# Statistics stage of an audio tower: diagonals on ScalarE, deviations all on VectorE, maxima by pairs

## The chip, the cores and the metric

The kernel runs on one core of a Trainium2 chip, in one launch. The metric is the device time of an execution in microseconds (us); the runs before the change took 1762.98 to 1764.51 us, with a median of 1764.41 us over three. A core has a matrix engine (TensorE, PE in the rows), a vector engine (VectorE, DVE), a scalar engine (ScalarE, ACT), a general engine (GpSimd, POOL) and a queue engine (SyncE, SP) that issues the DMA transfers. Each engine works through its own list of instructions in order, and the lists are tied together by semaphores that the kernel counts by hand.

## The reference

The whole program is a tokeniser followed by two attention blocks and two mixtures of experts. The change touches only the first part of the tokeniser: for each of 2048 blocks of 16 rows of 256 numbers, the weighted mean, the weighted variance and the plain maximum over the 16 rows.

```python
blocks = x.reshape(B, n_blocks, 16, 256)              # 128*16 = 2048 blocks in all
w = jnp.einsum('bnkd,do->bnko', blocks, w_proj_w)[..., 0] + w_proj_b[0]
w = jax.nn.softmax(w, axis=-1)                        # over the 16 rows of a block
wmean = jnp.einsum('bnk,bnkd->bnd', w, blocks)
diff = blocks - wmean[:, :, None, :]
wvar = jnp.einsum('bnk,bnkd->bnd', w, diff * diff)
wstd = jnp.sqrt(wvar + VAR_EPS)
bmax = blocks.max(axis=2)
stats = jnp.concatenate([wmean, wstd, bmax], axis=-1) # then projected, normalised, ...
```

## The kernel before

`stage_statistics` (line 256) handles 128 blocks at a time, one block to a partition, so there are 16 tiles (`NT`), and a tile of `x` is 128 partitions by 16 rows by 256 numbers, 2 MB. There are four buffers of `x` and of `diag` (`XB = 4`) and two of everything small. The order of the work is written by hand, engine by engine; `over` writes out the first tiles and turns the rest into a loop of four tiles.

For tile a the work goes so:

- SP loads `x` (L308), as soon as the variance of tile a-4 is done.
- VectorE (`head`) multiplies each of the 16 rows by the projection and sums it (L364, a custom instruction and the read of its accumulator for each row), adds the bias (L368), takes the negated maximum of the 16 logits (L370), then half of the block maximum (`maximum`, L355, a reduction that walks down the rows for 128 columns). By then ScalarE has the exponentials (L398); VectorE makes the weights (L375, L376) and takes the other half of the maximum (L355). After the head of tile a it subtracts the mean from rows 0 to 9 of tile a-1 (L384, `DB = 10`).
- GpSimd (`spread`) turns the 16 weights into 16 diagonal matrices (L327, one instruction of 2048 elements), then subtracts the mean from rows 10 to 15 of tile a-1 (L338).
- TensorE forms the mean by 16 matmuls with the diagonals (L433), and, after the squares, the variance of tile a-1 by 16 more (L441). A matmul of this 4-byte type shows as two records.
- ScalarE copies the mean out of PSUM twice (L405, L406), squares the deviations in place (L409, 4096 elements) and copies the variance of the tile before (L413).

The next stage, `stage_projection`, starts behind a barrier; its first instruction on ScalarE is L496.

Of the kernel before, what the change touches and what calls it, by code (L numbers as in the profile page):

```python
# [14 lines left out]
P = 128  # L15
# [240 lines left out]
def stage_statistics(K, stats, later):  # L256
# [7 lines left out]
    DB = 10  # L264
    with ExitStack() as ctx:
# [5 lines left out]
        prod = sb("prod", [P, BLK, D])  # L271
        logit = sb("logit", [P, 2, BLK])
# [21 lines left out]
        diff2_ready = K.sem("t_diff2_ready")  # L294
# [19 lines left out]
        def _(pool):  # L314
# [7 lines left out]
            pool.wait_ge(ident_steps, 2)  # L322

            def spread(a):
                pool.wait_ge(w_ready, a.t + 1)
                wait(pool, var_ready, a.t - XB + 1)
                pool.tensor_tensor(out=diag[:, a.k, :].rearrange("p (k m) -> p k m", k=BLK),  # L327
                                   in0=K.ident[:, :].rearrange("p (a m) -> p a m", a=1).broadcast_to([P, BLK, P]),
                                   in1=w[:, a.b, :].rearrange("p (k a) -> p k a", a=1).broadcast_to([P, BLK, P]),
                                   op=ALU.mult).then_inc(diag_ready, 1)  # L330

            def deviations(a):

                pool.wait_ge(mean_copied, a.t + 1)
                pool.wait_ge(max_ready, a.t * 2 + 2)
                K.hold(pool)
                rows = x[:, a.k, DB * D:BLK * D].rearrange("p (k d) -> p k d", d=D)
                pool.tensor_tensor(out=rows, in0=rows, in1=mean[:, a.b, :].rearrange("p (a d) -> p a d", a=1).broadcast_to([P, BLK - DB, D]),  # L338
                                   op=ALU.subtract).then_inc(diff2_ready, 1)

            def step(a):
                spread(a)
                deviations(a.at(-1))
            spread(tile(0, XB))
            over(pool, 1, NT, step, per=XB)
            deviations(tile(NT - 1, XB))

        @block.vector
        def _(dve):
# [3 lines left out]
            def maximum(a, half):  # L353
                W = D // 2
                dve.tensor_reduce(out=stats[:, ds(a.t * 3 * D + 2 * D + half * W, W)],  # L355
                                  in_=x[:, a.k, :].rearrange("p (k d) -> p d k", k=BLK)[:, half * W:(half + 1) * W, :],
                                  axis=AX, op=ALU.max).then_inc(max_ready, 1)

            def head(a):

                chain.start(a.t * 3)
                dve.wait_ge(x_loaded[a.k], a.turn * 16 + 16)
                for k in range(BLK):
                    last = dve.tensor_tensor_reduce(out=prod[:, k, :], in0=x[:, a.k, k * D:(k + 1) * D], in1=wproj[:, :],  # L364
                                                    scale=1.0, scalar=0.0, op0=ALU.mult, op1=ALU.add,
                                                    accum_out=logit[:, a.b, k:k + 1])
# [5 lines left out]
                maximum(a, 0)  # L372
# [5 lines left out]
                maximum(a, 1)  # L378

            def deviations(a):  # L380
                dve.wait_ge(mean_copied, a.t + 1)
                dve.wait_ge(max_ready, a.t * 2 + 2)
                rows = x[:, a.k, 0:DB * D].rearrange("p (k d) -> p k d", d=D)
                dve.tensor_tensor(out=rows, in0=rows, in1=mean[:, a.b, :].rearrange("p (a d) -> p a d", a=1).broadcast_to([P, DB, D]),  # L384
# [10 lines left out]
        def _(act):  # L395
            def weights(a):
# [4 lines left out]
            def squares(a):  # L401
                act.wait_ge(mean_ready, a.t + 1)
                wait(act, diff_ready, a.t - 1)
                wait(act, diff2_ready, a.t - 1)
                act.activation(mean[:, a.b, :], ps_mean[a.b][:, 0:D], ACT.Copy).then_inc(mean_copied, 1)  # L405
                act.activation(stats[:, ds(a.t * 3 * D, D)], ps_mean[a.b][:, 0:D], ACT.Copy)  # L406
# [1939 lines left out]
```

## Time and profile before

| what | before |
| --- | --- |
| runs, median of 3 | 1764.41 us |
| profiled execution, first to last instruction | 1799.4 us |
| statistics stage in it, up to the first instruction of the projection (L496) | 343.4 us |
| VectorE busy over the whole span | 1185.1 us (66%) |
| ScalarE busy over the whole span | 671.9 us (37%) |
| GpSimd busy over the whole span | 882.4 us (49%) |
| TensorE busy over the whole span | 1481.4 us (82%) |

The profiled execution is 35 us longer than the median of the runs. Busy shares are averages over stages that have different limits, so the statistics stage is read by itself: it is the first 343 us, about 7.6 of the page's 40 slices of 45 us each. In the tables of instructions a row gives line, engine, operation, output and inputs, the shape, the count, then busy time and mean length in ns, and the idle time ahead of the group with what ended it. In the rows in order of time the first number is the start in us, the second the length.

### The profile page before, as it was taken

To read this page: it belongs to the slowest core of one execution; us is meant where nothing else is said; L and a number is where in the kernel's file an instruction comes from. 1 tells how busy PE (TensorE), PEld (TensorE's weight loads), DVE (VectorE), ACT (ScalarE), POOL (GpSimd) and SP (SyncE) were. 2 spreads that over 40 slices of the span, in tenths; PEclk is the share of its full clock that TensorE was granted. 3 is DMA by queue.
4 is the path that set the end of the run, shared out by engine and by line. 5 is a ranking of instruction groups with operands and counts; after the bars stand their busy time and mean duration, and the time that the engine had idled before them with its cause. 6 is when DMAs were issued, how large, how long until landed. Compare 5 with 4: busy or idle time off the path is not lost. (4 is left out here: it accounts for less than half of the span.)

```text
span 1799.4 us, 28503 instructions
## 1 busy us (share of the span) xinstructions
PE 1481.4 (82%) x9600; PEld 1172.3 (65%) x9639; DVE 1185.1 (66%) x2233; ACT 671.9 (37%) x1095; POOL 882.4 (49%) x465
## 2 busy tenths in 40 slices
PE   3787777788999697774788888888744999999996
PEld 3666666678999654443567667667642777777774
DVE  7999999176666438995777777778461343333345
ACT  0222322451111216654334334334241466666631
POOL 3445445224333108994455455455146267676725
PEclk9999999899999698888999999999856999999998
DMA  4223223000000012343000000000004165555413
GB/s 190 94 94 139 95 93 105 0 0 1 1 0 1 24 73 80 119 144 135 1 1 1 0 0 0 0 0 1 31 18 151 60 226 200 219 201 218 179 42 118
DMA packets 45988, 137.36 MB, mean 76 GB/s; under 512 B 7681, under 2 KB 28513, under 8 KB 39777
## 3 DMA queue, kind: packets, MB, share of 16 engines
q1 hardware_dynamic: 39536, 122.06, 18.7%
q0 software_dynamic: 3072, 8.39, 1.5%
q10 hardware_dynamic: 3312, 6.03, 0.9%
q8 instruction: 39, 0.64, 0.1%
q14 instruction: 29, 0.23, 0.0%
HBM read 118.05 MB, written 18.42 MB: 76 GB/s over the span
## 5 line engine op out<-in xcount | busy, mean ns | idle before, releaser
L2202 DVE TENSOR_TENSOR g_hf<-g_silu,g_u 128x256 f32<-128x256 f32 x186 | 75.8, 421 | 181.5 <-ACT g_silu L2156 155.9
L1642 POOL TENSOR_TENSOR b_fold<-b_feat 128x1024 f32<-128x1024 f32 x32 | 75.2, 2349 | 215.2 <-ACT b_feat L1682 215.2
L2076 PE MATMUL g_u<-g_xg,w_b 128*128 128x256 bf16 x1518 | 169.7, 273 | 1.2 <-issue 1.2
L433 PE MATMUL ps_mean<-x,diag 128*128 128x256 f32 x512 | 123.4, 402 | 57.4 <-POOL diag L327 57.4
L2090 PE MATMUL g_d<-w_b,g_hb 128*128 128x256 bf16 x1116 | 165.2, 278 | 2.8 <-issue 2.8
L2076 PEld LDWEIGHTS g_u<-g_xg,w_b 128*128 128x128 bf16 x1518 | 146.7, 98 | 20.6 <-issue 1.3
L441 PE MATMUL ps_var<-x,diag 128*128 128x256 f32 x512 | 127.5, 412 | 34.4 <-ACT x L409 34.4
L433 PEld LDWEIGHTS ps_mean<-x,diag 128*128 128x128 f32 x512 | 102.0, 202 | 78.4 <-POOL diag L327 56.5
L1248 POOL TENSOR_TENSOR w_b<-w_f,w_b 128x2816 bf16<-128x2816 f32 x24 | 132.7, 5528 | 33.0 <-issue 30.9
L1756 PE MATMUL b_ps_f<-wb,b_xb 128*128 128x512 bf16 x546 | 132.4, 389 | 16.2 <-POOL b_xb L1654 12.4
L441 PEld LDWEIGHTS ps_var<-x,diag 128*128 128x128 f32 x512 | 105.0, 208 | 56.9 <-ACT x L409 33.6
L364 DVE CUSTOM_DVE_ANT_0 prod<-x,wproj 128x256 f32<-128x256 f32 x256 | 135.2, 592 | 10.1 <-DMA x<-in_x 10.1
L327 POOL TENSOR_TENSOR diag<-ident,w 128x2048 f32<-128x2048 f32 x16 | 57.8, 3611 | 168.9 <-DVE w L376 168.9
L2090 PEld LDWEIGHTS g_d<-w_b,g_hb 128*128 128x128 bf16 x1116 | 95.4, 98 | 69.1 <-issue 43.6
L1407 POOL TENSOR_TENSOR h<-h,e_rnd 128x512 f32<-128x512 f32 x64 | 132.4, 2106 | 9.2 <-ACT e_rnd L1463 9.2
L409 ACT ACTIVATE x<-x 128x4096 f32<-128x4096 f32 x16 | 57.9, 3619 | 195.0 <-POOL x L338 195.0
L1648 POOL TENSOR_TENSOR b_feat<-b_feat,b_frec 128x2048 f32<-128x2048 f32 x32 | 130.7, 4085 | 0.0
L1696 ACT ACTIVATE b_fT<-b_ps_t 128x512 f32<-128x512 f32 x128 | 69.2, 592 | 146.1 <-PE b_ps_t L1767 146.1
L2156 ACT ACTIVATE g_silu<-g_u 128x256 f32<-128x256 f32 x186 | 67.9, 379 | 132.7 <-PE g_u L2076 87.1
L355 DVE TENSOR_REDUCE stats<-x 128x2048 f32 (+1 forms) x32 | 117.4, 3667 | 0.0
L675 POOL TENSOR_TENSOR a_kh<-a_k,a_head 128x1024 f32<-128x1024 f32 x32 | 63.4, 2000 | 109.7 <-DVE a_k L824 109.7
L1251 POOL TENSOR_TENSOR w_b<-w_f,w_b 128x1280 bf16<-128x1280 f32 x24 | 63.0, 2626 | 95.6 <-ACT w_b L1240 95.6
(231 smaller groups left out, 3284.9 us busy)
## 6 DMA issues: line engine op xcount, KB each, us to landing
w_f<-in_f_up SPq DMA_DIRECT2D x24, 1408.0 KB, 5.8
x<-in_x SPq DMA_DIRECT2D x16, 2048.0 KB, 7.7
w_f<-in_f_down SPq DMA_DIRECT2D x24, 640.0 KB, 6.9
e_grow<-gates SPq DMA_DIRECT2D x8, 1024.0 KB, 4.7
slots<-zero SPq DMA_DIRECT2D x1, 5888.0 KB, 18.4
g_xr<-slots SPq DMA_DIRECT2D x23, 256.0 KB, 6.7
expert_outputs<-g_y ACTq DMA_DIRECT2D x23, 256.0 KB, 2.0
e_wu_f<-in_f_up SPq DMA_DIRECT2D x8, 352.0 KB, 5.3
```

The source lines that it names most:

```text
L355: dve.tensor_reduce(out=stats[:, ds(a.t * 3 * D + 2 * D + half * W, W)], in_=x[:, a.k, :].rearrange("p (k d) -> p d k", k=BLK)[:, half * W ...
L364: last = dve.tensor_tensor_reduce(out=prod[:, k, :], in0=x[:, a.k, k * D:(k + 1) * D], in1=wproj[:, :], scale=1.0, scalar=0.0, op0=ALU.mul ...
L433: last = pe.matmul(ps_mean[a.b][:, 0:D], diag[:, a.k, k * P:(k + 1) * P], x[:, a.k, k * D:(k + 1) * D], start=(k == 0), stop=(k == BLK - 1))
L441: last = pe.matmul(ps_var[a.b][:, 0:D], diag[:, a.k, k * P:(k + 1) * P], x[:, a.k, k * D:(k + 1) * D], start=(k == 0), stop=(k == BLK - 1))
L1248: pool.tensor_tensor(out=b[:, slot, 1, 0:up], in0=f[:, s, 0:up], in1=b[:, slot, 0, 0:up], op=ALU.subtract).then_inc(self.low_up, 1)
L1407: pool.tensor_tensor(out=hs, in0=hs, in1=rnd[:, (n.k * NO + j) % 4, :], op=ALU.add).then_inc(S["added"], 1)
L1642: pool.tensor_tensor(out=fold[:, j, :, :], in0=f[:, :, 0:half], in1=f[:, :, half:F1], op=ALU.add).then_inc(S["folded"], 1)
L1648: pool.tensor_tensor(out=f, in0=f, in1=frec[:, s, :].rearrange("p (h a) -> p h a", a=1).broadcast_to([P, 2 * H1, F1]), op=ALU.mult).then_i ...
L1756: last = pe.matmul(out[:, cols], xb[:, a.b, xh, c * P:(c + 1) * P], wb[:, wh, j, c, cols], start=(i == 0), stop=(i == len(parts) - 1))
L2076: last = pe.matmul(ps_u[bank][:, half * SB:(half + 1) * SB], wb[:, slot, wh, w0:w0 + P], x(xh, kc), start=(i == 0), stop=(i == len(parts) ...
L2090: last = pe.matmul(ps_d[n.b][:, a * D:(a + 1) * D], hb[0:w, n.b, hh, c, a * P:(a + 1) * P], wb[0:w, slot, wh, w0:w0 + D], start=(i == 0), ...
L2202: dve.tensor_tensor(out=hf[0:w, n.b, c, :], in0=silu[0:w, c % 2, :], in1=other, op=ALU.mult).then_inc(S["hf_ready"], 1)
```

## The change

The diagonals are built on ScalarE: 16 activations of 128 by 128, each a copy of the identity scaled by one column of the weights. VectorE subtracts the mean from all 16 rows. The block maximum is taken by pairs: one pairwise maximum of rows 0 to 7 with rows 8 to 15 into `peak` (the first half of `prod`), then 4 with 4 rows, 2 with 2, and 1 with 1. GpSimd does nothing per tile any more. ScalarE's order is rewritten: the squares of tile a-2 come first in a step, then the exponentials of tile a, the copies of the mean of tile a-1, the diagonals of tile a, and the copy of the variance of tile a-3.

```diff
@@ -261,7 +261,6 @@
 
     nc, ins = K.nc, K.ins
     XB = 4
-    DB = 10
     with ExitStack() as ctx:
         sb = lambda name, shape, dt=F32: ctx.enter_context(nc.sbuf_tensor(name, shape, dt))
         x = sb("x", [P, XB, BLK * D])
@@ -269,6 +268,7 @@
         wproj = sb("wproj", [P, D])
         bproj = sb("bproj", [P, 1])
         prod = sb("prod", [P, BLK, D])
+        peak = prod[:, 0:BLK // 2, :]
         logit = sb("logit", [P, 2, BLK])
         logitb = sb("logitb", [P, 2, BLK])
         mean = sb("t_mean", [P, 2, D])
@@ -291,7 +291,7 @@
         mean_ready = K.sem("t_mean_ready")
         mean_copied = K.sem("t_mean_copied")
         diff_ready = K.sem("t_diff_ready")
-        diff2_ready = K.sem("t_diff2_ready")
+        peak_ready = K.sem("t_peak_ready")
         square_ready = K.sem("t_square_ready")
         var_ready = K.sem("t_var_ready")
         var_copied = K.sem("t_var_copied")
@@ -319,47 +319,34 @@
             pool.wait_ge(ident_steps, 1)
             pool.affine_select(out=K.ident[:, :], in_=K.ident[:, :], compare_op=ALU.not_equal, fill=1.0,
                                base=0, pattern=[[-1, P]], channel_multiplier=1).then_inc(ident_steps, 1)
-            pool.wait_ge(ident_steps, 2)
-
-            def spread(a):
-                pool.wait_ge(w_ready, a.t + 1)
-                wait(pool, var_ready, a.t - XB + 1)
-                pool.tensor_tensor(out=diag[:, a.k, :].rearrange("p (k m) -> p k m", k=BLK),
-                                   in0=K.ident[:, :].rearrange("p (a m) -> p a m", a=1).broadcast_to([P, BLK, P]),
-                                   in1=w[:, a.b, :].rearrange("p (k a) -> p k a", a=1).broadcast_to([P, BLK, P]),
-                                   op=ALU.mult).then_inc(diag_ready, 1)
-
-            def deviations(a):
-
-                pool.wait_ge(mean_copied, a.t + 1)
-                pool.wait_ge(max_ready, a.t * 2 + 2)
-                K.hold(pool)
-                rows = x[:, a.k, DB * D:BLK * D].rearrange("p (k d) -> p k d", d=D)
-                pool.tensor_tensor(out=rows, in0=rows, in1=mean[:, a.b, :].rearrange("p (a d) -> p a d", a=1).broadcast_to([P, BLK - DB, D]),
-                                   op=ALU.subtract).then_inc(diff2_ready, 1)
-
-            def step(a):
-                spread(a)
-                deviations(a.at(-1))
-            spread(tile(0, XB))
-            over(pool, 1, NT, step, per=XB)
-            deviations(tile(NT - 1, XB))
 
         @block.vector
         def _(dve):
             chain = Chain(dve, steps)
             dve.wait_ge(const_loaded, 32)
 
-            def maximum(a, half):
-                W = D // 2
-                dve.tensor_reduce(out=stats[:, ds(a.t * 3 * D + 2 * D + half * W, W)],
-                                  in_=x[:, a.k, :].rearrange("p (k d) -> p d k", k=BLK)[:, half * W:(half + 1) * W, :],
-                                  axis=AX, op=ALU.max).then_inc(max_ready, 1)
+            def peaks(a):
+                half = BLK // 2
+                rows = x[:, a.k, :].rearrange("p (k d) -> p k d", k=BLK)
+                dve.tensor_tensor(out=peak[:, :, :], in0=rows[:, 0:half, :], in1=rows[:, half:BLK, :],
+                                  op=ALU.max).then_inc(peak_ready, 1)
+                dve.wait_ge(peak_ready, a.t + 1)
+
+            def maximum(a):
+                wide = BLK // 4
+                while wide > 1:
+                    chain.done(dve.tensor_tensor(out=peak[:, 0:wide, :], in0=peak[:, 0:wide, :],
+                                                 in1=peak[:, wide:2 * wide, :], op=ALU.max))
+                    wide //= 2
+                K.hold(dve)
+                dve.tensor_tensor(out=stats[:, ds(a.t * 3 * D + 2 * D, D)], in0=peak[:, 0, :], in1=peak[:, 1, :],
+                                  op=ALU.max).then_inc(max_ready, 1)
 
             def head(a):
 
-                chain.start(a.t * 3)
+                chain.start(a.t * 5)
                 dve.wait_ge(x_loaded[a.k], a.turn * 16 + 16)
+                wait(dve, max_ready, a.t)
                 for k in range(BLK):
                     last = dve.tensor_tensor_reduce(out=prod[:, k, :], in0=x[:, a.k, k * D:(k + 1) * D], in1=wproj[:, :],
                                                     scale=1.0, scalar=0.0, op0=ALU.mult, op1=ALU.add,
@@ -369,19 +356,20 @@
                                              scalar2=None, op0=ALU.add))
                 dve.tensor_reduce(out=nmax[:, a.b:a.b + 1], in_=logitb[:, a.b, :], axis=AX, op=ALU.max,
                                   negate=True).then_inc(nmax_ready, 1)
-                maximum(a, 0)
+                peaks(a)
                 dve.wait_ge(exp_ready, a.t + 1)
                 wait(dve, diag_ready, a.t - 1)
                 chain.done(dve.reciprocal(rsum[:, a.b:a.b + 1], esum[:, a.b:a.b + 1]))
                 dve.tensor_scalar(out=w[:, a.b, :], in0=expw[:, a.b, :], scalar1=rsum[:, a.b:a.b + 1],
                                   scalar2=None, op0=ALU.mult).then_inc(w_ready, 1)
-                maximum(a, 1)
+                maximum(a)
 
             def deviations(a):
+
                 dve.wait_ge(mean_copied, a.t + 1)
-                dve.wait_ge(max_ready, a.t * 2 + 2)
-                rows = x[:, a.k, 0:DB * D].rearrange("p (k d) -> p k d", d=D)
-                dve.tensor_tensor(out=rows, in0=rows, in1=mean[:, a.b, :].rearrange("p (a d) -> p a d", a=1).broadcast_to([P, DB, D]),
+                dve.wait_ge(peak_ready, a.t + 1)
+                rows = x[:, a.k, :].rearrange("p (k d) -> p k d", d=D)
+                dve.tensor_tensor(out=rows, in0=rows, in1=mean[:, a.b, :].rearrange("p (a d) -> p a d", a=1).broadcast_to([P, BLK, D]),
                                   op=ALU.subtract).then_inc(diff_ready, 1)
 
             def step(a):
@@ -393,33 +381,56 @@
 
         @block.scalar
         def _(act):
+            act.wait_ge(ident_steps, 2)
+
             def weights(a):
                 act.wait_ge(nmax_ready, a.t + 1)
                 act.activation(expw[:, a.b, :], logitb[:, a.b, :], ACT.Exp, bias=nmax[:, a.b:a.b + 1],
                                accum_out=esum[:, a.b:a.b + 1]).then_inc(exp_ready, 1)
 
-            def squares(a):
+            def means(a):
+
                 act.wait_ge(mean_ready, a.t + 1)
                 wait(act, diff_ready, a.t - 1)
-                wait(act, diff2_ready, a.t - 1)
                 act.activation(mean[:, a.b, :], ps_mean[a.b][:, 0:D], ACT.Copy).then_inc(mean_copied, 1)
                 act.activation(stats[:, ds(a.t * 3 * D, D)], ps_mean[a.b][:, 0:D], ACT.Copy)
+
+            def spread(a):
+
+                act.wait_ge(w_ready, a.t + 1)
+                wait(act, var_ready, a.t - XB + 1)
+                for k in range(BLK):
+                    last = act.activation(diag[:, a.k, k * P:(k + 1) * P], K.ident[:, :], ACT.Copy, scale=w[:, a.b, k:k + 1])
+                last.then_inc(diag_ready, 1)
+
+            def squares(a):
                 act.wait_ge(diff_ready, a.t + 1)
-                act.wait_ge(diff2_ready, a.t + 1)
                 act.activation(x[:, a.k, :], x[:, a.k, :], ACT.Square).then_inc(square_ready, 1)
 
             def variance(a):
                 act.wait_ge(var_ready, a.t + 1)
+                K.hold(act)
                 act.activation(stats[:, ds(a.t * 3 * D + D, D)], ps_var[a.b][:, 0:D], ACT.Copy).then_inc(var_copied, 1)
 
             def step(a):
+                squares(a.at(-2))
                 weights(a)
-                squares(a.at(-1))
-                variance(a.at(-2))
+                means(a.at(-1))
+                spread(a)
+                variance(a.at(-3))
             weights(tile(0, XB))
+            spread(tile(0, XB))
             weights(tile(1, XB))
+            means(tile(0, XB))
+            spread(tile(1, XB))
             squares(tile(0, XB))
-            over(act, 2, NT, step, per=XB)
+            weights(tile(2, XB))
+            means(tile(1, XB))
+            spread(tile(2, XB))
+            over(act, 3, NT, step, per=XB)
+            squares(tile(NT - 2, XB))
+            means(tile(NT - 1, XB))
+            variance(tile(NT - 3, XB))
             squares(tile(NT - 1, XB))
             variance(tile(NT - 2, XB))
             variance(tile(NT - 1, XB))
```

On VectorE, one tile of the steady loop, from the bias of the logits on (a row is line, operation, output, inputs, shape of the output or of the work). Before:

```order
L368 TENSOR_SCALAR logitb<-logit,bproj 128x16
L370 TENSOR_REDUCE nmax<-logitb 128x1
L355 TENSOR_REDUCE stats<-x 128x128
L375 RECIPROCAL rsum<-esum 128x1
L376 TENSOR_SCALAR w<-expw,rsum 128x16
L355 TENSOR_REDUCE stats<-x 128x128
L384 TENSOR_TENSOR x<-x,t_mean 128x2560
```

In place of the two reductions stands the pairwise maximum of 2048 elements ahead of the weights and three smaller ones behind them; the subtraction has grown to the whole tile.

The same place on VectorE after:

```order
L355 TENSOR_SCALAR logitb<-logit,bproj 128x16
L357 TENSOR_REDUCE nmax<-logitb 128x1
L331 TENSOR_TENSOR prod<-x 128x2048
L362 RECIPROCAL rsum<-esum 128x1
L363 TENSOR_SCALAR w<-expw,rsum 128x16
L338 TENSOR_TENSOR prod<-prod 128x1024
L338 TENSOR_TENSOR prod<-prod 128x512
L342 TENSOR_TENSOR stats<-prod 128x256
L372 TENSOR_TENSOR x<-x,t_mean 128x4096
```

The order of the steps around them is as it was: the subtraction of tile a-1 still follows the head of tile a.

On ScalarE, one tile of the loop before (REGISTER_ALU and ISA rows are address arithmetic):

```order
L398 ACTIVATE expw,esum<-logitb,nmax 128x16
L124 REGISTER_ALU
L405 ACTIVATE t_mean<-ps_mean 128x256
L406 ISA
L406 ACTIVATE stats<-ps_mean 128x256
L409 ACTIVATE x<-x 128x4096
L413 ISA
L413 ACTIVATE stats<-ps_var 128x256
```

The square stood behind the copies of the mean of its own tile. And one tile of ScalarE's loop after:

```order
L408 ACTIVATE x<-x 128x4096
L387 REGISTER_ALU
L388 ACTIVATE expw,esum<-logitb,nmax 128x16
L124 REGISTER_ALU
L395 ACTIVATE t_mean<-ps_mean 128x256
L396 ISA
L396 ACTIVATE stats<-ps_mean 128x256
L124 REGISTER_ALU
L403 ACTIVATE diag<-ident,w 128x128 x16
L413 ISA
L413 ACTIVATE stats<-ps_var 128x256
```

The square, now of tile a-2, has moved to the front, and the 16 activations that make the diagonals stand behind the copies of the mean of tile a-1.

## Rows read from the trace of the kernel before

**Rows 1.** The page: busy tenths in 40 slices of 45 us.
```profile
DVE  7999999176666438995777777778461343333345
POOL 3445445224333108994455455455146267676725
```

**Rows 2.** Busy time of each engine in two stretches (window, length, engines, PEclk, DMA).
```profile
172.00:194.00 22.00, 17.55 (x72) 14.17 (x70) 21.89 (x40) 4.83 (x6) 11.92 (x3) 0.92 0.25 95
...
185.20:187.80 2.60, 2.60 (x7) 2.05 (x7) 2.53 (x11) 0.94 (x4) 0.00 (x0) 0.50 0.00 0
```

**Rows 3.** In order of time: one period of VectorE, with GpSimd beside it.
```profile
174.54 2.94 DVE L384 TENSOR_TENSOR x<-x,t_mean 128x2560 f32<-128x2560 f32 x1
174.76 6.02 POOL L338 TENSOR_TENSOR x<-x,t_mean 128x1536 f32<-128x1536 f32 x1
...
177.41 3.66 DVE L364 CUSTOM_DVE_ANT_0 prod<-x,wproj 128x256 f32<-128x256 f32 x1
...
181.00 0.41 DVE L364 CUSTOM_DVE_ANT_0 prod<-x,wproj 128x256 f32<-128x256 f32 x1
...
186.30 0.23 DVE L368 TENSOR_SCALAR logitb<-logit,bproj 128x16 f32<-128x16 f32 x1
186.57 0.17 DVE L370 TENSOR_REDUCE nmax<-logitb 128x1 f32<-128x16 f32 x1
186.70 3.67 DVE L355 TENSOR_REDUCE stats<-x 128x2048 f32 x1
...
190.28 0.15 DVE L375 RECIPROCAL rsum<-esum 128x1 f32<-128x1 f32 x1
...
190.61 3.71 DVE L355 TENSOR_REDUCE stats<-x 128x2048 f32 x1
190.86 3.61 POOL L327 TENSOR_TENSOR diag<-ident,w 128x2048 f32<-128x2048 f32 x1 [10.08 <-DVE w L376]
...
194.24 2.92 DVE L384 TENSOR_TENSOR x<-x,t_mean 128x2560 f32<-128x2560 f32 x1
```

**Rows 4.** In order of time: the fill of the pipeline.
```profile
23.46 0.59 DVE L364 CUSTOM_DVE_ANT_0 prod<-x,wproj 128x256 f32<-128x256 f32 x1
...
23.82 9.20 PE L433 MATMUL ps_mean<-x,diag 128*128 128x256 f32 x32 [23.82 <-POOL diag L327]
...
37.13 2.90 DVE L384 TENSOR_TENSOR x<-x,t_mean 128x2560 f32<-128x2560 f32 x1
```

**Rows 5.** Groups by line: an addition of 256 elements, and the square.
```profile
L409 ACT ACTIVATE x<-x 128x4096 f32<-128x4096 f32 x16 | 57.9, 3619 | 195.0 <-POOL x L338 195.0
...
L574 DVE TENSOR_TENSOR h<-scaled,shift 128x256 f32 (+1 forms) x16 | 6.7, 419 | 0.0
```

**Rows 6.** In order of time: small activations of ScalarE; L497 reads its bias per partition.
```profile
346.13 0.49 ACT L497 ACTIVATE st<-stats,eps_var 128x256 f32<-128x256 f32 x1
...
346.53 0.40 ACT L498 ACTIVATE st<-stats 128x256 f32<-128x256 f32 x1
```

**Rows 7.** TensorE alone, in order of time: groups of 16 matmuls.
```profile
204.21 8.86 PE L441 MATMUL ps_var<-x,diag 128*128 128x256 f32 x32 [2.51 <-ACT x L409]
214.20 7.17 PE L433 MATMUL ps_mean<-x,diag 128*128 128x256 f32 x32 [1.13 <-POOL diag L327]
223.90 7.17 PE L441 MATMUL ps_var<-x,diag 128*128 128x256 f32 x32 [2.52 <-ACT x L409]
```

**Rows 8.** DMA issues on the page: size, and us from issue to landing.
```profile
x<-in_x SPq DMA_DIRECT2D x16, 2048.0 KB, 7.7
```

**Rows 9.** In order of time: the end of the stage.
```profile
312.19 2.89 DVE L384 TENSOR_TENSOR x<-x,t_mean 128x2560 f32<-128x2560 f32 x1
...
322.67 2.83 DVE L384 TENSOR_TENSOR x<-x,t_mean 128x2560 f32<-128x2560 f32 x1 [7.58 <-ACT t_mean L405]
...
332.56 10.13 PE L441 MATMUL ps_var<-x,diag 128*128 128x256 f32 x32 [3.25 <-ACT x L409]
...
343.39 0.42 ACT L496 ACTIVATE st<-stats 128x256 f32<-128x256 f32 x1 [0.28 <-PEq L265]
```

## The prediction

> **What bounds the kernel now.** I read the page's slices first [rows 1]: in the first seven VectorE stands at 9 in all but the first, GpSimd at 3 to 5. Then the busy time of one stretch inside the stage [rows 2]: of 22.00 us VectorE is busy 21.89, TensorE 17.55, GpSimd 11.92, ScalarE 4.83, and the DMA engines a quarter. So VectorE sets the time of a tile, and what matters is its list, start to start [rows 3]. Its period, from one subtraction (L384) to the next, is 194.24 - 174.54 = 19.70 us; from the first subtraction to the fifteenth the mean is (312.19 - 37.13) / 14 = 19.65 us [rows 4, 9]. The 19.70 us split into:
>
> - subtraction of 2560 elements: 177.41 - 174.54 = 2.87
> - first projected row: 181.00 - 177.41 = 3.59
> - the other 15 rows: 186.30 - 181.00 = 5.30, so 0.35 each
> - bias and logit maximum: 0.40
> - half of the block maximum: 190.28 - 186.70 = 3.58
> - weights: 0.33
> - the other half: 194.24 - 190.61 = 3.63
>
> The 3.59 us is not work: such a row takes 0.35. GpSimd's subtraction (L338) is in the way. It starts 0.22 us behind VectorE's, lasts 6.02 us for only 1536 elements, and ends at 180.78; the stalled instruction ends at 181.07 [rows 3]. Read together, GpSimd waits for VectorE's subtraction and then VectorE waits for GpSimd's. The first row behind a head with no subtraction about takes 0.59 us [rows 4]. GpSimd's diagonals (L327) and the reduction (L355) run side by side, 3.61 and 3.71 us, at their usual lengths [rows 3].
>
> **The change part by part.** *Stall.* With no GpSimd work per tile the first row costs 0.35 like the rest: -3.24 us a tile.
>
> *Subtraction.* 2560 elements grow to 4096. Two rows give a two-input operation's line: 0.419 us for 256 elements [rows 5], 2.83 us for 2560 with the least about it [rows 9], so 1.046 ns an element on top of 0.15 us. 4096 elements then take 4.44 us; the next instruction starts 0.07 us before the end, as behind L384 now, so 4.37: +1.50 us.
>
> *Maximum.* Two reductions, 7.21 us, go. By the same line the pairs of 2048, 1024, 512 and 256 elements take 2.29, 1.22, 0.69 and 0.42 us; three of them are waited for, at 0.04 us (L368 to L370 [rows 3]), and the last is overlapped by 0.07. Sum 4.67 us: -2.54 us. The trace has no wide pairwise maximum. Nearest below are subtractions and additions of the same form, which I take; above stands the reduction's own 3.67 us per 2048 elements, which would make the tree about 6.9 us.
>
> By the Trainium skill (VectorE: DVE Perf Modes, the perf-mode tier table) a reduction and a two-input operation on 4-byte numbers both run one element per cycle, so that a half would cost like the pair of 2048 and the tree would gain nothing; the sum below would lose its 2.54 us a tile. The row here differs: the reduction down the rows takes 3.67 us.
>
> *Period.* 19.70 - 3.24 + 1.50 - 2.54 = 15.42 us, 4.28 less.
>
> *Diagonals on ScalarE.* Sixteen activations with a scale per partition. The nearest is L497, 256 elements with a bias per partition, whose successor starts 0.40 us later [rows 6]; the square gives 3619 / 4096 = at most 0.88 ns an element [rows 5], so 128 elements fewer make it 0.29 us: 16 x 0.29 = 4.7 us, between 16 x 0.2 and 16 x 0.40. ScalarE then has at most 4.8 + 4.7 = 9.5 us of 15.4 [rows 2]. Its work hides under VectorE, unless an order binds them, so I lay out a tile from the start of its head, T: logit maximum ready T + 6.1, weights T + 8.7, tree done T + 11.1, subtraction of the tile before done T + 15.4. ScalarE squares tile a-2 from T to T + 3.6, ahead of the exponentials; diagonals T + 8.8 to 13.5; TensorE's mean, 7.17 us at full clock [rows 7], T + 13.6 to 20.8. The copies of it stand behind the next exponentials: ready at T + 22.4, wanted by VectorE at T + 26.5. Four us are spare.
>
> *TensorE.* Its work is unchanged: 2 x 7.17 = 14.34 us a tile. The variance of tile a-1 has its squares at T + 19.0 and runs T + 20.8 to 27.9; the next mean starts at T + 29.0. It idles about 1.1 us a tile, where it now idles 1.1 to 2.5 ahead of each group [rows 7].
>
> *Loads.* SP waits for the variance of tile a-4. It ends at T(a-4) + 43.3, and 7.7 us later [rows 8] the data is there, at 51.0; the head that needs it starts at 4 x 15.4 = 61.7.
>
> *Fill.* The first two heads have no stall and each loses 2.54 us, so VectorE would reach its first subtraction at 37.13 - 5.1 = 32.0. It needs the first mean, which starts about where it does now (weights 1.2 us sooner, diagonals 1 us longer) and takes 9.20 us [rows 4]: about 33.2. Gain 3.9 us.
>
> *Tail.* From the fifteenth subtraction, D, to the next stage are now 343.39 - 312.19 = 31.2 us [rows 9]. After: diagonals of the last tile done D + 2.3, mean D + 9.6, copied D + 10.0, subtraction of the whole tile D + 14.4, square D + 18.1, variance D + 25.3, and 0.7 to the next stage (332.56 + 10.13 to 343.39): 26.0. Gain 5.2, or 2.2 if the last variance again takes 10.13.
>
> *Sum.* 14 x 4.28 + 3.9 + 5.2 = 69.0 us, from 1799.4 to 1730.4 in a profiled execution. The median is 35 us (2.0%) lower; were the stage shorter there in proportion, the gain would be 67.6. 1764.4 less the one or the other is 1695.4 or 1696.8; I take 1696.
>
> **The rivals.** *TensorE becomes the bound.* It has 1.1 us of room. Behind some idle gaps the granted clock is 0.50 (1.2 GHz; the upper level is 2.4) for a while [rows 2], and a group then takes 8.86 us, 1.69 more [rows 7]. One such fall in every tile makes 16.1 us a tile: +0.7 x 14 = 10, so 1706. Two make 17.7: 1728. Against it: the gap of 1.13 us in the rows was followed by a full-speed group, and gaps get rarer.
>
> *The stall is the subtraction's own,* and any first row behind one waits 3.24 us: 18.7 us a tile, 1696 + 14 x 3.24 = 1741. Against it: the stall ends with GpSimd's instruction. The Trainium skill (SBUF — State Buffer, who interferes with whom) has the same: a VectorE instruction with two inputs in SBUF and a GpSimd instruction that reads SBUF exclude each other; the trace agrees in that 3.59.
>
> *The maximum is slow in itself:* tree 6.9 us, +2.2 a tile, 1727.
>
> *The change goes to the other side through ScalarE's order.* The copies of the mean of tile a-1 stand ahead of the diagonals of tile a, and that mean needs the diagonals of tile a-1. This ring takes 16 activations, 7.17 us of matmuls and about 0.8 of copies and hand-overs: 12.7 us at 0.29 each. It decides from 15.4, 0.47 us an activation, and passes today's period from 0.73. At 0.9 the tile would take 22.4 us and the kernel about 1764 + 14 x 2.7 - 9 = 1793. Only ScalarE rows of some 700 elements are that long; against it also the 0.40 at twice the width.
>
> **How the numbers follow.** VectorE-bound as summed: 0.70; its own range is 1688 to 1703 (period 15.0 to 15.7: a subtraction scaled from 2.87 by 1.6 costs 4.59, the tail 3 more; the tree a little cheaper the other way). One clock fall a tile: 0.12, 1703 to 1713. Two: 0.04. Stall stays: 0.05. Slow maximum: 0.04. ScalarE's ring: 0.04, of it 0.01 near no change and 0.03 slower. Better than 1688: 0.01. The range 1688 to 1713 holds the first two, 0.82. Faster by over 0.2% (3.5 us, about what a measurement of this kernel can tell from no change) 0.96, within 0.2% 0.01, slower 0.03.
>
> **What would show it.** Right: the projected rows 0.35 us apart from the first on; VectorE's subtraction about 4.4 us with no idle time ahead of it but once at the start; period 15.4; the projection's first activation near 274 us. Wrong: idle time on VectorE ahead of the subtraction (ScalarE's ring, or TensorE late), groups of 8.86 us in every tile, activations over 0.47 us apart, or a first row still over 3 us.

## The result, and the profile after

The changed kernel took 1704.28 us (median of four runs, 1701.52 to 1706.33) against 1764.46 before: 60.2 us less, a ratio of 0.9653 with a 95% interval of 0.9642 to 0.9665. Forecast were 1696, 1688 to 1713, and faster. It was timed once more in a later set of runs (experiment 11): 1699.86, ratio 0.9644 (0.9624 to 0.9664).

The page of the changed kernel (40 slices, now 42.6 us each) shows GpSimd empty in the stage and VectorE full to the sixth slice, where [rows 1] has it full to the seventh:

```profile
DVE  7999992766664378876787777778464343333345
...
POOL 0000000243332059974535445453255766766735
```

Busy times of 100 us inside the stage (length, TensorE and its weight loads, VectorE, ScalarE, GpSimd, granted clock, DMA share, GB/s), to be held against [rows 2]:

```profile
100.00:200.00 100.00, 91.07 (x416) 78.33 (x415) 97.11 (x282) 61.72 (x136) 0.00 (x0) 1.00 0.37 141
```

VectorE is still the bound; TensorE has gone from 80 to 91% busy, and its granted clock (third from the end) is 1.00 here, 0.92 in [rows 2]. One period in order of time (start, length), the answer to [rows 3]:

```profile
158.01 4.42 DVE L372 TENSOR_TENSOR x<-x,t_mean 128x4096 f32<-128x4096 f32 x1
...
162.34 0.42 DVE L351 CUSTOM_DVE_ANT_0 prod<-x,wproj 128x256 f32<-128x256 f32 x1
...
162.69 0.42 DVE L351 CUSTOM_DVE_ANT_0 prod<-x,wproj 128x256 f32<-128x256 f32 x1
...
167.99 0.23 DVE L355 TENSOR_SCALAR logitb<-logit,bproj 128x16 f32<-128x16 f32 x1
...
168.35 2.28 DVE L331 TENSOR_TENSOR prod<-x 128x2048 f32<-128x2048 f32 x1
...
168.77 0.36 ACT L395 ACTIVATE t_mean<-ps_mean 128x256 f32<-128x256 f32 x1
...
170.66 0.16 DVE L362 RECIPROCAL rsum<-esum 128x1 f32<-128x1 f32 x1
...
171.00 1.94 DVE L338 TENSOR_TENSOR prod<-prod 128x1024 f32<-128x1024 f32 x2
171.13 4.79 ACT L403 ACTIVATE diag<-ident,w 128x128 f32<-128x128 f32 x16 [1.72 <-DVE w L363]
173.23 0.42 DVE L342 TENSOR_TENSOR stats<-prod 128x256 f32 x1 [0.28 <-DVE prod L338]
173.57 4.42 DVE L372 TENSOR_TENSOR x<-x,t_mean 128x4096 f32<-128x4096 f32 x1
```

The first projected row takes 162.69 - 162.34 = 0.35 us like the rest: the stall is gone. The period is 15.56 us. The one idle gap of VectorE above 0.04 us in this period stands ahead of the last pair, 0.28 us. In the same view, the fill and the end of the stage, against [rows 4, 9]:

```profile
33.56 4.43 DVE L372 TENSOR_TENSOR x<-x,t_mean 128x4096 f32<-128x4096 f32 x1 [1.04 <-ACT t_mean L395]
...
160.49 7.17 PE L444 MATMUL ps_mean<-x,diag 128*128 128x256 f32 x32 [1.42 <-ACT diag L403]
...
167.50 7.07 PE L452 MATMUL ps_var<-x,diag 128*128 128x256 f32 x32
...
251.47 4.42 DVE L372 TENSOR_TENSOR x<-x,t_mean 128x4096 f32<-128x4096 f32 x1
...
277.59 0.42 ACT L507 ACTIVATE st<-stats 128x256 f32<-128x256 f32 x1 [0.28 <-PEq L264]
```

From first to fifteenth subtraction 14 periods of 15.565 us; the stage ends at 277.6 us.

### The profile page after: what moved, and what is told of

Read it like the earlier page. It is cut to its first block and busy times, and to the rows that moved or that the text cites. A ratio compares the mean times of both kernels' runs of the same rounds, so it can differ in the third digit from the quotient of the medians.

```text
span 1702.6 us, 28795 instructions
## 1 busy us (share of the span) xinstructions
PE 1460.2 (86%) x9639; PEld 1167.6 (69%) x9639; DVE 1120.6 (66%) x2265; ACT 748.2 (44%) x1351; POOL 731.0 (43%) x433
## 5 line engine op out<-in xcount | busy, mean ns | idle before, releaser
L444 PE MATMUL ps_mean<-x,diag 128*128 128x256 f32 x512 | 118.6, 391 | 46.1 <-ACT diag L403 46.1
L1767 PE MATMUL b_ps_f<-wb,b_xb 128*128 128x512 bf16 x576 | 138.6, 388 | 13.9 <-POOL b_xb L1665 11.9
L452 PE MATMUL ps_var<-x,diag 128*128 128x256 f32 x512 | 113.2, 379 | 1.7 <-ACT x L408 1.7
L452 PEld LDWEIGHTS ps_var<-x,diag 128*128 128x128 f32 x512 | 97.2, 190 | 15.2 <-ACT x L408 2.1
L1767 PEld LDWEIGHTS b_ps_f<-wb,b_xb 128*128 128x128 bf16 x576 | 57.2, 100 | 72.2 <-POOL b_xb L1665 12.6
L1693 ACT ACTIVATE b_feat<-b_feat 128x2048 f32<-128x2048 f32 x32 | 61.2, 1911 | 87.6 <-DVE b_feat L1887 87.6
L351 DVE CUSTOM_DVE_ANT_0 prod<-x,wproj 128x256 f32<-128x256 f32 x256 | 89.7, 422 | 10.1 <-DMA x<-in_x 10.0
```

The costliest lines, as they stand in the source:

```text
L444: last = pe.matmul(ps_mean[a.b][:, 0:D], diag[:, a.k, k * P:(k + 1) * P], x[:, a.k, k * D:(k + 1) * D], start=(k == 0), stop=(k == BLK - 1))
L452: last = pe.matmul(ps_var[a.b][:, 0:D], diag[:, a.k, k * P:(k + 1) * P], x[:, a.k, k * D:(k + 1) * D], start=(k == 0), stop=(k == BLK - 1))
L1767: last = pe.matmul(out[:, cols], xb[:, a.b, xh, c * P:(c + 1) * P], wb[:, wh, j, c, cols], start=(i == 0), stop=(i == len(parts) - 1))
```

## The experiments

The change has three parts: the diagonals on ScalarE, with ScalarE's new order (A), the whole subtraction on VectorE (B), the maxima by pairs (C). Six kernels make every combination that is neither before nor after. Period is the mean between the first and fifteenth subtraction, stage end the first instruction of the projection, both from each kernel's profile. Experiments 0 to 3, 4 to 7, 8 and 9, and 10 and 11 ran on one chip each; every ratio is to the kernel before, run in the same set. The diffs of 1 to 3 and 10 are against the kernel before, those of 4 to 9 against the changed kernel. They show the lines that matter, and "..." stands for what is left out.

| parts | run | us, median | ratio to before (95%) | period, us | stage end, us |
| --- | --- | --- | --- | --- | --- |
| none | 0 | 1763.95 | 1.0001 (0.9992 to 1.0011) | 19.65 | 340.3 |
| B | 1 | 1736.41 | 0.9841 (0.9824 to 0.9857) | 18.01 | 313.9 |
| A | 2 | 1734.98 | 0.9833 (0.9817 to 0.985) | 17.35 | 309.6 |
| C | 3 | 1773.37 | 1.0046 (1.0029 to 1.0063) | 20.15 | 348.8 |
| B, C | 4 | 1750.41 | 0.9927 (0.991 to 0.9944) | 18.85 | 327.6 |
| A, C | 5 | 1731.96 | 0.9819 (0.9802 to 0.9835) | 17.20 | 306.8 |
| A, B | 6 | 1737.14 | 0.9843 (0.9827 to 0.9859) | 17.89 | 315.1 |
| A, B, C | the change | 1704.28 | 0.9653 (0.9642 to 0.9665) | 15.57 | 277.6 |

**0. The kernel before, for a second profile.**

> The kernel before, unchanged, for a second profile. The statistics stage takes 343 us again whatever the execution: VectorE has no idle time in it. If the first profile's 1799 us came from the last stage alone (450.6 us there, 414.7 in the profile of the changed kernel), this one is near 1763 us with a last stage near 415; if the attention and expert stages in between really got longer with the change, they are 1 to 2 us shorter here than in the changed kernel (191.3, 230.1 and 471.8 against 193.1, 231.4 and 473.4).

Its span was 1761.3 us, and the period was 19.65 us as in the first profile. So all but 3 us of what the first profile's 1799.4 us have above this lie outside the statistics stage. The last stage from its start on, the first profile of before and then the second, busy columns as above:

```profile
1350.00:1799.00 449.00, 406.49 (x3342) 305.17 (x3340) 171.20 (x311) 228.37 (x364) 263.75 (x133) 0.94 0.45 162
```

```profile
1348.00:1761.00 413.00, 397.57 (x3340) 304.40 (x3338) 171.27 (x311) 228.31 (x363) 265.97 (x133) 0.98 0.49 176
```

The same instructions, 36 us longer: that one execution was held up in the last stage, at work that the change does not touch. The statistics stage was not 343 us again, as I expected, but 340.3: the last variance, 10.13 us in [rows 9], here takes 7.17 us.

```profile
332.45 7.17 PE L441 MATMUL ps_var<-x,diag 128*128 128x256 f32 x32 [1.55 <-ACT x L409]
...
340.33 0.42 ACT L496 ACTIVATE st<-stats 128x256 f32<-128x256 f32 x1 [0.28 <-PEq L265]
```

**1. B alone.** GpSimd keeps the diagonals.

```diff
-    DB = 10
...
-            over(pool, 1, NT, step, per=XB)
...
+            over(pool, 0, NT, spread, per=XB)
...
-                rows = x[:, a.k, 0:DB * D].rearrange("p (k d) -> p k d", d=D)
...
+                rows = x[:, a.k, :].rearrange("p (k d) -> p k d", d=D)
```

> The kernel before with one part of the change alone: VectorE subtracts all 16 rows, GpSimd keeps the diagonals, the maxima stay reductions. Theory (two instructions with two inputs each exclude each other on VectorE and GpSimd): the first projected row loses its 3.24 us, the subtraction grows by 1.46, so 17.9 us a tile and about 1764 - 14 x 1.8 - 2 = 1737. Rival (the stall is the subtraction's own): 21.1 us a tile, 1785.

1736.41 us, 18.01 us a tile: as the theory of the expectation (from here on, the exclusion theory) has it, to 0.1 us a tile. The stall is not the subtraction's own, since the longer subtraction on VectorE has none behind it.

**2. A alone.** GpSimd keeps its 6 rows of the subtraction.

```diff
-                pool.tensor_tensor(out=diag[:, a.k, :].rearrange("p (k m) -> p k m", k=BLK), ...
...
+                for k in range(BLK):
+                    last = act.activation(diag[:, a.k, k * P:(k + 1) * P], K.ident[:, :], ACT.Copy, scale=w[:, a.b, k:k + 1])
```

> The kernel before with the diagonals on ScalarE alone (and ScalarE's new order); GpSimd keeps its 6 rows of the subtraction, the maxima stay reductions. Theory: the diagonals on GpSimd ran beside a reduction, which shares nothing with them, so VectorE's list is as long as before: 19.6 us a tile, 1764 within 4. Rival (diagonals were on the path, or their place on GpSimd delayed its subtraction): a gain of up to 14 x 0.2, or a loss if ScalarE's order binds.

Wrong: 1734.98 us, 29 less. In order of time:

```profile
187.41 3.45 POOL L330 TENSOR_TENSOR x<-x,t_mean 128x1536 f32<-128x1536 f32 x1 [13.32 <-ACT t_mean L395]
...
190.26 0.63 DVE L363 TENSOR_SCALAR w<-expw,rsum 128x16 f32<-128x16 f32 x1
...
194.40 2.81 DVE L371 TENSOR_TENSOR x<-x,t_mean 128x2560 f32<-128x2560 f32 x1
...
197.13 0.41 DVE L351 CUSTOM_DVE_ANT_0 prod<-x,wproj 128x256 f32<-128x256 f32 x1
...
197.48 0.41 DVE L351 CUSTOM_DVE_ANT_0 prod<-x,wproj 128x256 f32<-128x256 f32 x1
```

GpSimd's subtraction now starts when the mean is copied (187.4), under VectorE's first reduction, and takes 3.45 us instead of the 6.02 of [rows 3]. By the time VectorE subtracts, it is over, and the first projected row takes 0.35. So the stall came from the place in GpSimd's list: there the diagonals of tile a stood ahead of the subtraction of tile a-1, and held it back until VectorE's own subtraction. This edit gives ScalarE its new order too, but that did not bring the mean sooner. In the kernel before the mean is copied at the same point, under the first reduction, and GpSimd's subtraction starts 7 us later:

```profile
187.08 0.36 ACT L405 ACTIVATE t_mean<-ps_mean 128x256 f32<-128x256 f32 x1
...
194.43 6.02 POOL L338 TENSOR_TENSOR x<-x,t_mean 128x1536 f32<-128x1536 f32 x1
```

What is left of the collision falls on the weights (L363), 0.63 us here and up to 2.06 in other tiles of the steady run, against 0.23 alone.

**3. C alone.**

```diff
-                maximum(a, 0)
+                peaks(a)
...
-                maximum(a, 1)
+                maximum(a)
```

> The kernel before with the maxima by pairs alone; GpSimd keeps diagonals and 6 rows. Theory (exclusion): the pairs behind the weights now have two inputs and meet GpSimd's diagonals, 3.6 us; the second pair waits some 3.3 us for them: 19.65 - 1.27 - 1.06 + 3.3 = 20.6 us a tile, about 1778, slower than before. Rival (only the subtraction stalls): 17.3 us a tile, 1731.

1773.37 us, slower than before by 0.3 to 0.6%. In order of time; the row of L365 holds two pairs, 1024 and 512 elements, 1.94 us together where nothing is in their way:

```profile
174.27 5.23 DVE L365 TENSOR_TENSOR prod<-prod 128x1024 f32<-128x1024 f32 x2
174.52 4.43 POOL L329 TENSOR_TENSOR diag<-ident,w 128x2048 f32<-128x2048 f32 x1 [11.94 <-DVE w L390]
...
178.92 3.89 POOL L340 TENSOR_TENSOR x<-x,t_mean 128x1536 f32<-128x1536 f32 x1
...
179.79 3.30 DVE L369 TENSOR_TENSOR stats<-prod 128x256 f32 x1 [0.29 <-DVE prod L365]
```

The reduction could run beside GpSimd's diagonals; the pairs cannot. The second pair waits for the diagonals, and the last pair, 0.42 us of work, waits for GpSimd's subtraction and takes 3.30. The direction and the first wait were as expected; I had the subtraction's stall where it was, and it has moved ahead to the last pair.

**4. B and C,** diagonals on GpSimd.

```diff
...
+            over(pool, 0, NT, spread, per=XB)
...
```

> The changed kernel with the diagonals back on GpSimd as one instruction a tile (and ScalarE's old order); maxima by pairs and the whole subtraction on VectorE. Theory (exclusion): the second pair waits for GpSimd's diagonals, some 3.3 us: 15.56 + 3.3 = 18.9 us a tile, about 1704 + 46 = 1750. Rival (diagonals on GpSimd are free, as beside the reduction): 15.6 us a tile, 1704.

1750.41 us, 18.85 us a tile: both as the exclusion theory says. The row of the two pairs takes 5.23 us, as in experiment 3. Here part C costs 14 us on top of B alone.

**5. A and C,** 6 rows of the subtraction on GpSimd.

```diff
+            over(pool, 0, NT, deviations, per=XB)
...
-                rows = x[:, a.k, :].rearrange("p (k d) -> p k d", d=D)
...
+                rows = x[:, a.k, 0:DB * D].rearrange("p (k d) -> p k d", d=D)
```

> The changed kernel with 6 of the 16 rows of the subtraction back on GpSimd. Theory (exclusion): the subtraction shrinks by 1.46 us, the first projected row waits 3.24 us again: 17.3 us a tile, 1704 + 25 = 1729. Rival (the wait was GpSimd's diagonals' doing or is hidden): 14.3 us, where TensorE's two groups bind, 1687.

1731.96 us, 17.20 us a tile: the size is right and the place is not. In order of time, two neighbouring tiles:

```profile
165.57 4.59 POOL L332 TENSOR_TENSOR x<-x,t_mean 128x1536 f32<-128x1536 f32 x1 [10.90 <-ACT t_mean L410]
...
167.10 3.09 DVE L377 TENSOR_SCALAR w<-expw,rsum 128x16 f32<-128x16 f32 x1
...
184.07 5.08 DVE L352 TENSOR_TENSOR prod<-prod 128x1024 f32<-128x1024 f32 x2
...
184.62 3.97 POOL L332 TENSOR_TENSOR x<-x,t_mean 128x1536 f32<-128x1536 f32 x1 [14.46 <-ACT t_mean L410]
```

No projected row waits but the one behind the first subtraction (3.66 us). In the one tile the weights do, 16 numbers in 3.09 us; in the next the pairs, 5.08 us instead of 1.94. Wherever GpSimd's instruction falls among VectorE's in experiments 2 to 5, VectorE pays some 3 us, or up to 1.8 where a reduction covers most of it.

**6. A and B,** reductions instead of pairs.

```diff
-                peaks(a)
+                maximum(a, 0)
...
-                maximum(a)
+                maximum(a, 1)
```

> The changed kernel with the maxima as two reductions again. Theory: 2.31 + 2.57 us go, 7.21 come: 17.9 us a tile, 1704 + 33 = 1737, and the same period as with the subtraction alone moved. Rival (another engine had a part in the period): any other time.

1737.14 us, 17.89 us a tile, the same as B alone (1736.41). Where VectorE has the whole subtraction and reductions, it does not matter which engine makes the diagonals. The pairs are worth 33 us here, and need the diagonals off GpSimd for it.

**7. Every diagonal built twice.** The first copy goes into a tile that nobody reads.

```diff
                 for k in range(BLK):
+                    act.activation(again[:, k, :], K.ident[:, :], ACT.Copy, scale=w[:, a.b, k:k + 1])
                     last = act.activation(diag[:, a.k, k * P:(k + 1) * P], K.ident[:, :], ACT.Copy, scale=w[:, a.b, k:k + 1])
```

> The changed kernel with every diagonal of a tile built twice on ScalarE, the first time into a tile that nobody reads: 32 activations, 9.5 us instead of 4.8. ScalarE is then busy 14.6 us of a tile. If only busy time counted, VectorE would still bind at 15.6 and the time stay near 1704 to 1706. If the ring binds (diagonals, mean, copy of the mean, next diagonals): 9.5 + 7.2 + 0.9 = 17.6 us a tile, 1704 + 29 = 1733.

1771.99 us, 19.52 us a tile, 68 us slower than the changed kernel although ScalarE's list would fit under VectorE's. The ring binds, but it is longer than the 17.6 us that I gave it, and the kernel 39 us slower than that forecast. The mean of one turn and then one whole turn in order of time, and TensorE's clock in the first part of its mean (columns as above, PEclk third from the end):

```profile
165.20 10.23 PE L446 MATMUL ps_mean<-x,diag 128*128 128x256 f32 x32 [3.18 <-ACT diag L405]
...
176.09 0.40 ACT L404 ACTIVATE again<-ident,w 128x128 bf16<-128x128 f32 x1
...
185.15 0.39 ACT L405 ACTIVATE diag<-ident,w 128x128 f32<-128x128 f32 x1
...
185.67 8.55 PE L446 MATMUL ps_mean<-x,diag 128*128 128x256 f32 x32 [3.33 <-ACT diag L405]
...
194.34 0.38 ACT L396 ACTIVATE t_mean<-ps_mean 128x256 f32<-128x256 f32 x1 [4.73 <-PE ps_mean L446]
...
194.88 0.40 ACT L404 ACTIVATE again<-ident,w 128x128 bf16<-128x128 f32 x1
```

```profile
185.67:188.50 2.83, 2.83 (x7) 2.29 (x8) 2.76 (x5) 2.83 (x2) 0.00 (x0) 0.50 0.94 405
```

Diagonals 9.4 us, mean 8.6, copies and hand-overs 0.7: 18.8 us from the one L404 to the next. The mean takes 8.6 instead of 7.2 because TensorE, which now waits 3.3 us ahead of it where it waited 1.4 in the changed kernel, starts at a granted clock of 0.50 (1.2 GHz). In the turn before it takes 10.2 us and the turn 20.4, which is how the mean turn comes to 19.5.

**8. No subtraction at all.** The variance is formed as the weighted mean of the squares less the squared mean.

```diff
-                dve.tensor_tensor(out=rows, in0=rows, in1=mean[:, a.b, :]..., op=ALU.subtract).then_inc(diff_ready, 1)
+                dve.tensor_tensor(out=stats[:, ds(a.t * 3 * D + D, D)], in0=ps_var[a.b][:, 0:D], in1=mean[:, a.b, :],
+                                  op=ALU.subtract).then_inc(var_copied, 1)
...
+                act.activation(mean[:, a.b, :], ps_mean[a.b][:, 0:D], ACT.Square).then_inc(mean_copied, 1)
```

> The changed kernel without the subtraction: ScalarE squares x itself, TensorE forms the weighted mean of the squares, and VectorE takes the squared mean off it (one operation of 256 elements a tile). VectorE's list falls from 15.6 to about 11.7 us a tile. If TensorE is next with 2 x 7.1 us: 14.2 us a tile, 18 us less there, and the subtraction leaves the tail too (4 us): about 1682. If ScalarE's order or the loads bind before that, less gain: 1690 or more.

1673.36 us, 0.9484 of before (0.9471 to 0.9497): 26.5 to 31 us under the changed kernel, and 9 us better than expected. Busy time in the same 100 us, and TensorE in order of time:

```profile
100.00:200.00 100.00, 100.00 (x465) 88.27 (x464) 82.08 (x307) 66.67 (x148) 0.00 (x0) 1.00 0.39 147
```

```profile
159.35 7.07 PE L427 MATMUL ps_mean<-x,diag 128*128 128x256 f32 x32
166.26 7.07 PE L435 MATMUL ps_var<-x,diag 128*128 128x256 f32 x32
173.16 7.07 PE L427 MATMUL ps_mean<-x,diag 128*128 128x256 f32 x32
```

TensorE has no gap left: 173.16 - 159.35 = 13.81 us a tile, where I had counted 14.2 from single groups (back to back a group starts 6.91 us after the one before). VectorE now waits, for the loads of x, which wait for TensorE's variances. So the matmuls themselves are the next bound. The variance is now a difference of two larger numbers; what that does to its accuracy no run here measures.

**9. The last pair behind the subtraction of the tile before.**

```diff
                 deviations(a.at(-1))
+                top(a)
```

> The changed kernel with the last pairwise maximum of a tile moved behind the subtraction of the tile before, so that nothing waits for the pair ahead of it. If the 0.28 us ahead of the last pair is the wait and address arithmetic in front of it, the period falls by 0.2 to 0.3 us to 15.3, and the time by 3 to 4 us to 1700; if it only moves, nothing changes.

1701.86 us, ratio 0.9642 (0.9628 to 0.9655): not to be told from the changed kernel (0.9653 and 0.9644). In order of time:

```profile
156.50 4.42 DVE L379 TENSOR_TENSOR x<-x,t_mean 128x4096 f32<-128x4096 f32 x1
160.84 0.42 DVE L349 TENSOR_TENSOR stats<-prod 128x256 f32 x1
161.40 0.43 DVE L358 CUSTOM_DVE_ANT_0 prod<-x,wproj 128x256 f32<-128x256 f32 x1
```

The 0.28 us ahead of the last pair are gone, and the period is 15.43 us, 0.14 less, half of what I expected. The other half has moved: the next projected row waits for the pair (`max_ready`) and starts 0.14 us behind its end.

**10. Two lines of GpSimd's list exchanged** in the kernel before.

```diff
             def step(a):
+                deviations(a.at(-1))
                 spread(a)
-                deviations(a.at(-1))
```

> The kernel before with two lines of GpSimd's list exchanged: the subtraction of 6 rows of tile a-1 now stands ahead of the diagonals of tile a; nothing else is changed. Theory from the run with the diagonals alone on ScalarE: the subtraction there began as soon as the mean was copied, under a reduction, and VectorE's first projected row no longer waited, so the place in GpSimd's list made the stall. Then about 17.3 us a tile, 1764 - 14 x 2.3 = 1732 to 1736. Rival (the stall needs GpSimd's subtraction, wherever it stands): 19.6 us a tile, 1764.

Four runs: 1783.06, 1730.57, 1783.31 and 1783.77 us: one run is as expected, and the other three are slower than either theory has it. The kernel before, run in the same set, kept to 1762 to 1767. The profile is of one run at 1783, and its excess lies in the statistics stage alone: that ends at 361.0 us, and the later stages take 1420.3, as in the second profile of before (1421.0). So the same program runs in one of two courses. In order of time:

```profile
176.14 0.39 ACT L405 ACTIVATE t_mean<-ps_mean 128x256 f32<-128x256 f32 x1 [3.94 <-PE ps_mean L433]
...
176.81 3.45 POOL L338 TENSOR_TENSOR x<-x,t_mean 128x1536 f32<-128x1536 f32 x1 [11.00 <-ACT t_mean L405]
179.22 3.73 DVE L384 TENSOR_TENSOR x<-x,t_mean 128x2560 f32<-128x2560 f32 x1
180.22 6.19 POOL L327 TENSOR_TENSOR diag<-ident,w 128x2048 f32<-128x2048 f32 x1
...
182.86 3.82 DVE L364 CUSTOM_DVE_ANT_0 prod<-x,wproj 128x256 f32<-128x256 f32 x1
...
186.54 10.01 PE L433 MATMUL ps_mean<-x,diag 128*128 128x256 f32 x32 [3.67 <-POOL diag L327]
```

GpSimd and VectorE alternate: GpSimd subtracts, VectorE's subtraction waits for its end, GpSimd's diagonals wait for that, and the projected row waits for the diagonals. Because the diagonals come late, so does the mean, and with it the next subtraction on GpSimd: diagonals, mean, subtraction and diagonals again now stand in a ring of 20.4 us. As in experiment 7, the mean is the longest term: it starts 3.7 us after TensorE's last work, at a granted clock of 0.50 for the first 3.1 us, and takes 10.0 us instead of 7.2. What decides between the two courses is not shown. The run at 1730.57 is the time that I expected of the exchange, but it was not profiled, so that its course is the one of experiment 2 is argued and not shown.

**11. The changed kernel again.**

> The changed kernel once more, for a second profile. If the 4 us by which its later stages were longer than in the second profile of the kernel before (first attention 193.1 against 191.3, second 473.4 against 471.9) belong to the change, they come back; if they vary from execution to execution, this one lies anywhere between.

1699.86 us; period 15.57 and stage end 277.3 us, as in the first profile. Its later stages together are as long as in the second profile of before: 1698.2 - 277.3 = 1420.9 against 1761.3 - 340.3 = 1421.0 us. The 4 us by which they were longer in the first profile of the changed kernel (1702.6 - 277.6 = 1425.0) belong to that execution, not to the change.

## Why the prediction was right, point by point

**The bound.** Right: VectorE's list set the period before and sets it after, and the loads come in time. The mean is copied at 169.13 and wanted at 173.57, so 4.4 us are spare on ScalarE's side, 4 forecast.

**The period,** 15.42 forecast, 15.565 measured. Term by term from the rows of one period: subtraction 4.33 (forecast 4.37), 16 projected rows 5.65 (5.65), bias and logit maximum 0.36 (0.40), first pair 2.31 (2.33), weights 0.34 (0.33), the other pairs 2.57 (2.34). The line through two rows, 256 and 2560 elements, held at 512, 1024, 2048 and 4096 (0.69, 1.22, 2.28 and 4.42 us). So the pairs cost 4.88 us where the two reductions cost 7.21, and the cases in which the pairs gain little or nothing did not come. The term that was mis-sized is the wait ahead of the last pair: I took 0.04 us from L368 and L370; it is 0.28 in the loop. In the first four tiles, written out ahead of the loop, it is 0.15 (the fourth: from 62.01 + 1.94 to 64.10), so that some 0.13 us go with the address that the loop works out; the rest, a wait and a semaphore step (`K.hold`) ahead of the pair, is not split further. 14 x 0.145 = 2.0 us. The 14 periods gave 14 x (19.65 - 15.565) = 57.2 us of the 59.9 forecast; the other 0.7 is the 0.05 by which the period that I split up, 19.70, is above the mean.

**The stall.** The term, 3.24 us, was right, and so were its two parties. What I had not seen is why it was there. I read it as the price of having GpSimd subtract at all. Experiments 2 and 5 show that the price depends on where GpSimd's instruction falls: 0.3 to 1.8 us a tile in the steady run if it starts under a reduction, some 3 if it starts against the pairs or just ahead of the weights. The Trainium skill (SBUF — State Buffer, who interferes with whom) says that a VectorE operation with two inputs in SBUF and a GpSimd operation that reads SBUF exclude each other for the whole instruction, that a reduction does not take part, and that an operation of one tensor and scalars can, under conditions on its operands. The rows of experiments 2, 3 and 5 agree with all three: the 5.23 us of the pairs, GpSimd's 3.45 us under a reduction, and the 3.09 us of the weights.

**The parts do not add up.** My sum gave each part a price of its own. A alone brings 29 us and on top of B nothing; C alone costs 9 us, on top of B 14, and on top of A and B brings 33. The sum was right for the whole, because with all three no GpSimd work is left per tile. Applied to the kernels in between it would have been wrong for A, for C and for B with C, and for A with C in the place of the wait.

**ScalarE.** Sixteen activations take 4.79 us (forecast 4.7). The ring that I gave 0.04 exists: experiment 7 closes it. My point for passing today's period, 0.73 us an activation, was too far out: at twice 0.29 the tile already takes 19.5, because I priced the mean in the ring at 7.17, and it takes 8.6 to 10.2 once TensorE idles over 3 us ahead of it. That rival stood nearer than I thought, though 0.29 is well clear of it.

**TensorE.** Its granted clock was 1.00 in the 100 us shown, with groups of 7.07 and 7.17 us and 1.4 us of idle time a tile, 1.1 forecast. The case of a fall in every tile did not come.

**Fill and tail.** 3.6 (3.9) and, from the fifteenth subtraction on, 26.1 us (26.0). But the tail of before, 31.2 us, was that of one execution; in the second profile it is 28.2, as the last variance ran at full clock. So of my 5.2 us only 2.1 are there on that basis. I had named the 10.13 us group as something that could come again after; I had not asked whether it is always there before.

**Sum.** Of the 69.0 us, the stage gave 65.8 against the first profile (343.4 - 277.6) and 62.7 against the second. Of the 6.3 us that the second figure falls short, 2.7 are the period, 3.1 the tail, and most of the rest the fill. The runs gave 60.2 in the first set and 64.3 in experiment 11; between profiles of the changed kernel the later stages differ by 4 us, which is the size of what is left. The excess of the first profile over the median, which I spread over the stages in proportion, lay in the last stage (36 us) and in the last variance (3 us).

**The range.** 1704.28 lies within 1688 to 1713, but 1.3 us above the 1688 to 1703 that I gave the case that came, and in the band of one clock fall a tile, which did not come. That the whole range held it was luck as to the reason; 1699.86 in experiment 11 lies in the narrow band.

## What to carry to other kernels

Where instructions of two engines exclude each other, as here, the cost of an instruction is not its own length alone but also what it meets, and that is set by the order of the lists: look at which instruction runs beside which before giving work on GpSimd a price, and look whether changing one operation to another kind makes it start to collide, as the pairs did where the reduction had not. Look for rings through an in-order queue, and price the matmuls in them at the lower clock too: in the rings of experiments 7 and 10 TensorE idled over 3 us ahead of the mean, and the mean took 8.6 to 10.2 us instead of 7.2. A profile that is longer than the runs should be searched for the stage that is longer before its rows are turned into time.

## What the runs showed that I had not expected

- A 16-element operation on VectorE (weights, one tensor and one scalar per partition) took 3.09 us instead of 0.23 while GpSimd subtracted.
- The same kernel, by the exchange of two lines, ran at 1730.6 or at 1783 us, with nothing between in four runs.
- Matmul groups of 7.17 us start 6.91 us apart when they follow each other without a gap: 13.81 us a tile, not 14.34.
